# A four-layer graph network on eight cores: another static merge of two threads' programs, the second further behind the first

## The diff under test

Only ORDER changes: the order in which each engine interleaves the slots of thread 0 (`0*n`), thread 1 (`1*n`) and the weights' preparation (`w*n`). The slots themselves, their instructions and the waits in them stay as they are, and so do buffers, banks and data. In TensorE's row, thread 1 begins after 18 slots of thread 0 instead of 6, and the row ends with 69 slots of thread 1 alone (before the 26 last slots of each thread) instead of 42. The preparation's places in the rows of ScalarE, VectorE and GpSimd move too.

```diff
--- before.py
+++ after.py
@@ -84,32 +84,32 @@
 
 ORDER = dict(
     tensor="""
-        w*1 0*6 1*6 0*12 1*9 0*9 1*3 0*4 1*9 0*17 1*4 0*9 1*11 0*9 1*12 0*7 1*6 0*8 1*10 0*1 1*3 0*12 1*8 0*2 1*1 0*9
-        1*17 0*3 1*1 0*13 1*8 0*9 1*10 0*5 1*3 0*7 1*9 0*6 1*5 0*3 1*7 0*5 1*2 0*13 1*6 0*9 1*12 0*12 1*3 0*12 1*4 0*5
-        1*9 0*14 1*11 0*1 1*9 0*3 1*6 0*3 1*3 0*3 1*3 0*3 1*3 0*3 1*8 0*8 1*1 0*1 1*3 0*3 1*5 0*4 1*1 0*4 1*6 0*1 1*2
-        0*1 1*2 0*5 1*1 0*2 1*2 0*2 1*2 0*3 1*1 0*4 1*2 0*8 1*3 0*6 1*7 0*8 1*2 0*3 1*8 0*13 1*3 0*8 1*3 0*4 1*8 0*2 1*6
-        0*3 1*11 0*15 1*13 0*3 1*8 0*5 1*4 0*1 1*2 0*3 1*3 0*3 1*3 0*3 1*3 0*3 1*8 0*6 1*1 0*3 1*3 0*3 1*3 0*2 1*2 0*1
-        1*1 0*4 1*3 0*2 1*3 0*2 1*2 0*1 1*1 0*5 1*3 0*2 1*4 0*1 1*3 0*8 1*2 0*6 1*5 0*8 1*1 0*3 1*42 0*26 1*26""",
+        w*1 0*18 1*3 0*9 1*3 0*4 0*23 1*9 0*1 1*3 0*11 1*13 0*7 1*20 0*8 1*4 0*1 1*2 0*5 1*3 0*7 1*3 0*11 1*7
+        0*3 1*3 0*13 1*9 0*9 1*11 0*23 1*1 0*3 1*14 0*10 1*10 0*3 1*3 0*9 1*23 0*12 1*3 0*14 1*1 0*6 1*3 0*3 1*5
+        0*8 1*3 0*1 1*3 0*3 1*4 0*6 1*2 0*3 1*1 0*7 1*8 0*1 1*1 0*11 1*12 0*3 1*14 0*2 1*3 0*3 1*3 0*7 1*3 0*3
+        1*9 0*4 1*3 0*5 1*5 0*3 1*3 0*5 1*1 0*1 1*4 0*8 1*1 0*3 1*6 0*13 1*2 0*8 1*1 0*3 1*1 0*1 1*3 0*2 1*3 0*3
+        1*4 0*3 1*2 0*3 1*6 0*8 1*1 0*1 1*4 0*3 1*3 0*5 1*2 0*1 1*6 0*3 1*5 0*3 1*1 0*7 1*8 0*5 1*3 0*10 1*13
+        0*2 1*12 0*2 1*2 0*1 1*3 0*3 1*3 0*5 1*3 0*3 1*8 0*8 1*1 0*5 1*3 0*1 1*5 0*8 1*1 0*3 1*69 0*26 1*26""",
     scalar="""
-        0*1 w*1 0*1 1*1 w*1 1*1 0*7 w*1 1*7 w*1 0*25 w*3 0*8 1*21 w*1 0*3 1*1 w*1 1*3 0*15 w*2 0*3 1*8 w*3 0*1 1*3 w*1
-        1*9 0*11 1*3 0*3 1*3 0*6 1*4 0*1 1*17 0*5 1*3 0*12 1*9 0*10 1*9 0*11 1*3 0*9 1*4 0*1 1*17 0*8 1*6 0*9 1*6 0*3
-        1*3 0*18 1*18 0*22 1*1 0*11 1*11 0*12 1*22 0*8 1*8 0*2 1*6 0*4 1*3 0*3 1*3 0*2 1*3 0*11 1*8 0*2 1*3 0*3 1*3 0*1
-        1*2 0*1 1*1 0*1 1*2 0*1 1*1 0*1 1*2 0*8 1*3 0*3 1*1 0*2 1*1 0*1 1*2 0*6 1*7 0*16 1*16 0*24 1*8 0*11 1*16 0*12
-        1*24 0*14 1*11 0*2 1*3 0*2 1*3 0*3 1*3 0*5 1*3 0*9 1*8 0*3 1*2 0*2 1*1 0*1 1*4 0*4 1*3 0*2 1*1 0*4 1*5 0*2 1*3
-        0*1 1*2 0*6 1*7 0*16 1*40 0*34 1*34""",
+        0*1 w*1 0*1 1*1 w*1 1*1 0*28 1*4 0*4 1*3 w*1 0*11 w*5 0*9 w*1 0*10 w*1 1*25 0*11 1*8 w*1 0*3 1*3 0*3 1*9
+        w*1 0*3 1*3 0*1 1*4 w*1 1*2 0*5 1*1 0*21 1*11 0*1 1*3 w*1 0*11 1*6 0*3 1*1 0*7 1*5 0*5 w*1 0*12 1*3 0*10
+        1*18 0*8 1*9 0*3 1*21 0*39 1*15 0*6 1*4 0*8 1*8 0*10 1*3 0*18 1*22 0*5 1*11 0*1 1*6 0*6 1*3 0*5 1*3 0*4
+        1*7 0*3 1*9 0*16 1*11 0*24 1*3 0*8 1*2 0*3 1*5 0*3 1*3 0*3 1*4 0*3 1*2 0*3 1*11 0*8 1*3 0*11 1*15 0*3
+        1*1 0*17 1*24 0*6 1*11 0*3 1*3 0*2 1*3 0*2 1*3 0*5 1*3 0*3 1*7 0*16 1*69 0*34 1*34""",
     vector="""
-        w*1 0*1 w*1 0*1 1*1 w*1 1*1 0*10 w*1 1*10 0*10 w*1 0*5 1*6 w*1 1*1 0*10 w*1 1*8 0*11 1*9 w*1 1*1 0*12 w*1 1*8
-        0*6 w*1 1*3 w*4 1*9 w*2 0*9 w*1 0*4 1*6 w*1 0*5 1*3 0*1 1*13 0*8 1*5 0*3 1*1 0*9 1*11 0*9 1*9 0*13 1*6 0*6 1*16
-        0*11 1*6 0*12 1*11 0*19 1*9 0*6 1*3 0*6 1*6 0*20 1*13 0*6 1*6 0*3 1*6 0*6 1*9 0*3 1*11 0*3 1*3 0*3 1*3 0*4 1*6
-        0*9 1*3 0*2 1*3 0*3 1*3 0*3 1*3 0*3 1*6 0*5 1*1 0*1 1*2 0*3 1*3 0*8 1*5 0*5 1*1 0*7 1*3 0*10 1*3 0*1 1*5 0*5 1*1
-        0*3 1*1 0*1 1*2 0*6 1*8 0*9 1*5 0*11 1*18 0*6 1*14 0*3 1*1 0*6 1*8 0*3 1*1 0*3 1*8 0*3 1*3 0*4 1*6 0*5 1*6 0*9
-        1*3 0*3 1*3 0*3 1*3 0*6 1*6 0*3 1*3 0*4 1*1 0*4 1*10 0*5 1*1 0*7 1*3 0*11 1*4 0*5 1*2 0*1 1*3 0*2 1*3 0*1 1*8
-        0*8 1*2 0*1 1*3 0*1 1*7 0*2 1*11 0*5 1*22 0*1 1*5 0*4 1*4""",
+        0*1 w*1 0*1 w*1 1*1 w*1 1*1 0*35 1*7 w*3 0*11 1*3 w*2 1*6 w*1 0*12 1*1 0*3 1*8 0*3 1*10 0*9 1*8 0*4 1*12
+        0*6 1*3 w*1 1*3 0*11 w*4 1*3 0*18 w*1 1*13 0*13 1*6 0*26 1*8 w*1 1*3 0*9 w*1 1*18 0*10 1*10 0*3 1*3 0*5
+        1*6 0*7 w*1 0*8 1*8 0*9 1*3 0*6 1*9 0*3 1*6 0*6 1*3 0*9 1*9 0*3 1*1 0*4 1*2 0*2 1*1 0*3 1*5 0*8 1*6 0*1
+        1*1 0*3 1*9 0*3 1*11 0*3 1*3 0*2 1*3 0*8 1*3 0*4 1*6 0*2 1*3 0*3 1*3 0*7 1*6 0*11 1*4 0*8 1*2 0*7 1*4
+        0*9 1*4 0*8 1*1 0*3 1*6 0*3 1*1 0*3 1*5 0*3 1*3 0*3 1*4 0*3 1*4 0*3 1*2 0*3 1*3 0*3 1*7 0*6 1*10 0*3 1*1
+        0*4 1*5 0*5 1*3 0*3 1*1 0*3 1*6 0*3 1*9 0*4 1*11 0*2 1*6 0*4 1*3 0*9 1*3 0*7 1*6 0*11 1*3 0*5 1*3 0*1
+        1*9 0*2 1*12 0*1 1*4 0*8 1*6 0*1 1*2 0*1 1*3 0*1 1*17 0*1 1*11 0*5 1*6 0*1 1*21 0*4 1*4""",
     gpsimd="""
-        w*1 0*2 1*2 w*1 0*23 w*1 0*9 w*1 1*32 0*50 1*50 0*48 1*48 0*51 1*30 0*6 1*27 0*75 1*51 0*1 1*1 0*6 1*18 0*35 1*5
-        0*1 1*7 0*8 1*44 0*73 1*49 0*6 1*18 0*35 1*12 0*13 1*48 0*7 1*7""",
+        0*2 w*2 0*32 1*2 w*2 1*22 0*32 1*9 0*1 1*1 0*14 1*32 0*3 1*4 0*45 1*11 0*3 1*3 0*33 1*31 0*1 1*3 0*17
+        1*14 0*6 1*34 0*52 1*17 0*6 1*6 0*24 1*51 0*35 1*1 0*9 1*30 0*55 1*35 0*6 1*1 0*18 1*8 0*35 1*79 0*13
+        1*48 0*7 1*7""",
     sync="""
-        w*1 0*216 1*216 0*123 1*123 0*109 1*110 0*1""",)
+        w*1 0*216 1*216 0*123 1*123 0*109 1*109 0*1 1*1""",)
 
 
 def gnn_stack_kernel(nc, x, weights_in, feature_vecs, row_vecs, out):
```

## The program it belongs to

```python
def reference(x, adj, ...):                        # x (32, 256, 256), adj (256, 256)
    x = _layernorm(x + L0(x, adj, weight, bias))   # (adj @ x) @ W + b
    x = _layernorm(x + L1(x, adj, adj, ...))       # 3 gated recurrent steps
    x = _layernorm(x + L2(x, adj, ...))            # attention, mask added
    x = _layernorm(x + L3(x, ..., adj))            # attention, mask by where; o + ln(o)
    return x

def L1(x, in_mat, out_mat, ...):
    h = x
    for _ in range(3):
        a_in = jnp.einsum('nm,bmd->bnd', in_mat, h)
        a_out = jnp.einsum('nm,bmd->bnd', out_mat, h)
        av = jnp.concatenate([a_in, a_out], axis=-1)
        z = jax.nn.sigmoid(_lin(av, w3_w, w3_b) + _lin(h, u3_w, u3_b))
        r = jax.nn.sigmoid(_lin(av, w4_w, w4_b) + _lin(h, u3_w, u3_b))
        hv = jnp.tanh(_lin(av, w5_w, w5_b) + _lin(r * h, u5_w, u5_b))
        h = (1.0 - z) * h + z * hv
    return h

def L2(x, adj, ...):                               # 8 heads of 32
    scores = jnp.einsum('bqhd,bkhd->bhqk', q, k) / jnp.sqrt(jnp.float32(HD))
    scores = scores + (1.0 - adj)[None, None, :, :] * -1000000000.0
    attn = jax.nn.softmax(scores, axis=-1)
    out = jnp.einsum('bhqk,bkhd->bqhd', attn, v).reshape(b, n, d)
    return out @ Wo + bo
```

## Baseline

| | before |
|---|---|
| time, median of 3 | 329.36 us (329.21 to 330.12) |
| span of the profiled execution, slowest core | 308.7 us |
| spans of the 8 cores | 303.3 to 308.7 us |
| TensorE busy | 256.4 us (83%) |
| VectorE busy | 236.1 us (76%) |
| ScalarE busy | 173.9 us (56%) |
| GpSimd busy | 147.9 us (48%) |
| mean granted TensorE clock, slowest core | 0.932 of full speed |

### Profiler output for the unedited kernel

One profiled execution on the slowest core, in us unless ns is written; L12 is line 12 of the kernel. 1 busy time (PEld: TensorE's weight loads), 2 busy tenths in 40 slices (PEclk: granted clock), 3 DMA queues, 4 the chain that ended last, 5 costly groups with the idle time before them and its releaser, 6 DMA issues. The chain is left out here.

```text
span 308.7 us, 6374 instructions; the slowest of 8 cores (303.3 to 308.7 us)
## 1 busy us (share of the span) xinstructions
PE 256.4 (83%) x2324; PEld 176.1 (57%) x2324; DVE 236.1 (76%) x619; ACT 173.9 (56%) x344; POOL 147.9 (48%) x146
## 2 busy tenths in 40 slices
PE   7496899929999999998799888979989988984800
PEld 6375564416645555543648667857667767873500
DVE  2479769985364754597878998996798898999784
ACT  3424792704354555255269999945359899963100
POOL 0088634462064733356230548755050555887171
PEclk9969999998999999999989999977999999998575
DMA  6992000000000000001434300000334320000103
GB/s 169 259 360 81 3 0 0 3 1 0 2 0 0 2 0 0 2 0 35 93 85 103 91 12 2 2 1 3 78 79 101 87 71 3 2 2 1 34 1 102
DMA packets 11327, 14.44 MB, mean 47 GB/s; under 512 B 1952, under 2 KB 10144, under 8 KB 11168
## 3 DMA queue, kind: packets, MB, share of 16 engines
q1 hardware_dynamic: 11296, 14.04, 16.8%
HBM read 6.69 MB, written 1.05 MB: 25 GB/s over the span
## 5 line engine op out<-in xcount | busy, mean ns | idle before, releaser
L626 ACT ACTIVATE p_sb<-sp,s_min 128x256 f32<-128x256 f32 x128 | 57.6, 506 | 8.3 <-DVE s_min L803 8.1
L803 DVE CUSTOM_DVE_ANT_0 sp<-bank,neg_mask 128x256 f32<-128x256 f32 x128 | 48.1, 420 | 5.4 <-issue 3.8
L925 POOL TENSOR_TENSOR pt_hi<-pt,zero 128x512 f16<-128x512 f32 x24 | 25.1, 1048 | 47.1 <-ACT pt L614 47.1
L497 PE MATMUL bank<-ident,p_sb 128*128 128x128 f32 x256 | 40.3, 283 | 2.6 <-DVE pt_lo L661 2.1
L497 PEld LDWEIGHTS bank<-ident,p_sb 128*128 128x128 f32 x256 | 28.2, 143 | 4.3 <-issue 1.8
L479 PE MATMUL bank<-v_hi,pt_hi 128*128 128x33 f16 x256 | 25.4, 179 | 5.8 <-POOL pt_lo L928 3.8
L458 PE MATMUL bank<-ks,qs 96*128 96x256 f16 x128 | 24.8, 279 | 5.6 <-DVE s_min L803 4.3
L897 POOL TENSOR_TENSOR keep<-tz,hF 128x512 f32<-128x512 f32 x12 | 16.3, 1361 | 25.9 <-ACT tz L560 25.9
L928 POOL TENSOR_TENSOR pt_lo<-pt,pt_hi 128x512 f16<-128x512 f32 x24 | 27.8, 1162 | 1.6
L661 DVE TENSOR_TENSOR pt_lo<-bank,pt_hi 128x512 f16<-128x512 f32 x40 | 27.1, 684 | 1.3 <-ACT pt_hi L618 1.3
L250 PE MATMUL bank<-af_hi,W_hi 128*128 128x512 f16 x72 | 27.3, 379 | 0.0
(11 more groups left out here) (137 smaller groups left out, 704.6 us busy)
## 6 DMA issues: line engine op xcount, KB each, us to landing
raw_b<-in_weights SPq DMA_DIRECT2D x1, 2304.0 KB, 17.5
qs<-q_hi SPq DMA_DIRECT2D x32, 64.0 KB, 2.0
ks<-k_hi SPq DMA_DIRECT2D x32, 64.0 KB, 2.0
raw_a<-in_weights SPq DMA_DIRECT2D x3, 512.0 KB, 11.4
rows<-in_x SPq DMA_DIRECT2D x4, 256.0 KB, 6.1
raw_a<-in_weights SPq DMA_DIRECT2D x4, 256.0 KB, 9.6
qs<-q_lo SPq DMA_DIRECT2D x16, 64.0 KB, 2.0
ks<-k_lo SPq DMA_DIRECT2D x16, 64.0 KB, 2.0
```

The source lines that it names most:

```text
L497: last = nc.tensor.transpose(T.PT[u % 2][:, i * P:(i + 1) * P], T.p_sb[:, u % 3, j, m * P:(m + 1) * P], ident[:, :])
L626: A(T.p_sb[:, n % 3, j, :], T.sp[:, n % 3, j, :], ACT.Exp, bias=T.s_min[:, n % 3, j:j + 1], scale=-1.0).then_inc(T.S["p_exp"], 1)
L803: V.tensor_tensor_reduce(out=T.sp[:, n % 3, j, :], in0=T.SC[:, j * N:(j + 1) * N], in1=neg_mask[:, L, unit(n)[0] % KT, :], scale=1.0 / (WS ...
L925: G.tensor_tensor(hi, copy, zero[:, 0:1].to_broadcast([P, 2 * KT * P]), ALU.add).then_inc(T.S["pt_hi_pool"], 1)
```

## Forecast, written ahead of the run

ScalarE was taken to set the pace where both threads are in attention, with TensorE nearly full through most of the span. Sum: 329.4 + 5 (tail) + 3 (start) - 5 (gains) = 332.4, predicted as 332.5 us, range 321 to 343 us.

## On the chip

New time over old: 1.0267, so slower.

| | before | after |
|---|---|---|
| time, median of 6 | 328.95 us (328.0 to 330.12) | 337.79 us (337.62 to 339.19) |
| slowest core's span, profiled execution | 308.7 us | 335.8 us |
| TensorE / VectorE / ScalarE busy | 256.4 / 236.1 / 173.9 us | 286.3 / 232.7 / 177.6 us |
| mean granted TensorE clock, slowest core | 0.932 | 0.823 |

The kernel became slower by 2.7% (ratio 1.0267, 95% interval 1.0243 to 1.0291), 8.8 us.

What follows compares the result with a forecast made beforehand.

Steps and rivals of the forecast that it cites:

- The lone tail: End of attention: 9 units (two exponentials, one copy each) move from the shared part to thread 1 alone; 5 us lost.
- The failed step: Recurrent steps and two attention layers: larger distance fills TensorE's idle time, ScalarE stops being the limit; together about 5 us gained.
- The other half of the term: Recurrent steps: larger distance can fill TensorE's idle 5.6 us of 20; counted within the joint gain of about 5 us.
- The pause of 5.6 us in the recurrent steps: Between 60 and 80 us: TensorE idle 5.6 us of 20 with two threads close together; a larger distance can fill it.
- The start: Kernel start: thread 0 gets 54 slots while thread 1 gets 6, before 57 and 31; estimated 3 us lost.

Runs made afterwards that it cites:

- three joins over 48 or 60 slots: Before's and after's merges joined: before with only the longer tail, 347.1 us; before with only the new start, 339.46 us; after with the old tail, 343.03 us.

## Review

### Why the prediction was wrong

It said 332.5 us, 1% slower, from 329.4; the kernel took 337.8 us, 2.7% slower. The side was right and the loss was a third of what came: 3.1 us forecast, 8.8 measured. "At full clock" below means cores whose mean granted clock is 0.92 or more, where the kernel before has a median span of 306.45 us and the changed one 312.35 us (two cores).

**The main cause** is the larger distance in the two attention layers, which ends in 69 slots of thread 1 alone instead of 42. With this part of the change alone (the old table to slot 230 of thread 0, the new one from there) the kernel took 334.83 us against 328.88 us beside it, 5.95 of the 8.8 us; at full clock 312.95 against 306.45 us. That kernel makes the distance in one piece, by holding thread 1 back for 33 slots, and the changed kernel makes it from the start on, so the two are not the same in the first attention layer; the last layer and the tail take about as long in both (54.5 and 32.4 us in the changed kernel, 53.9 and 33.2 us in this one, on cores at 0.98 to 1.00 in the layer, and at 0.94 and 0.90 in the tail).

**The lone tail** was forecast as +5 us: 9 units leave the shared part at 1.28 us each and join the tail at 1.83 us each, -11.5 and +16.5. On a core that runs alike up to the attention in the kernel before and in the one with only this part of the change, thread 0 came 7.85 us earlier and the way from its end to thread 1's grew by 14.3 us, in sum +6.5. The mechanism was right; both sizes came out smaller, and their sum 1.5 us larger.

**The failed step is the gain of 5 us** that was set against it for two things together: the idle time of the recurrent steps would be filled, and "TensorE can use its idle 2.4 us of each 20" once thread 0's attention meets thread 1's projections instead of its attention. In attention none of it shows: with this part of the change alone the kernel lost 6.5 us at full clock, more than the tail term of 5 us by itself. Thread 0's last layer took 53.9 us where it had taken 53.75, with TensorE busy 50.6 us of 55 instead of 50.0. In the middle of that layer ScalarE did stop being the limit, 24.8 us of 31 instead of 30.0 of 32, but VectorE stood at 28.2 of 31 as it had at 28.9 of 32. The prediction had named VectorE's 18.40 us of 20 and then reckoned only with the engine above it. That VectorE is what held the layer is argued from these shares; no run made VectorE's work smaller. The other half of the term, in the recurrent steps, did come, and the start took it back (below).

**The pause of 5.6 us in the recurrent steps** was read as two threads too close together. It was VectorE's masks and biases, five instructions and 5.6 us in one piece, ahead of an operand of TensorE. Moving this one item to a place where VectorE has room, and nothing else, took the kernel to 322.99 us, 5.9 us faster than before (7.1 us at full clock). In that place the five instructions take 1.3 us. The change moves the item too, and there as well it takes about 1.3 us. So the part of the change that lies in the start and the recurrent steps had 6 to 7 us in hand.

**The start** was forecast as +3 us. The new table up to slot 180 and the old one behind it took 331.35 us against 328.88 us: 2.5 us slower, though the pause is gone in it (at full clock 305.2 against 306.45 us, 1.25 faster). Beside the kernel with only the masks moved it is 5.85 us slower at full clock (305.2 against 299.35 us). So some 6 us of the pause's gain were given back between start and slot 190, twice the 3 us forecast. Thread 1's last tanh of the recurrent steps starts at 141.0 us in the one and 135.3 us in the other, 5.7 us apart, about as much. No run tells the late start from the larger distance and from the 10 slots of catching up; that split stays open.

**The clock** was not in the sum at all. At equal clock the loss is about 6 us; the time is that of the slowest of eight cores, and 18 of the changed kernel's 48 cores were at a mean clock under 0.845 (median 335.6 us, against 332.9 us for those at 0.845 to 0.87), where of 128 cores of before 9 were. The page before the change showed clocks of 0.93 to 0.95 beside a time 20 us over its span, and that difference should have been taken as a warning that the timed executions ran at another clock than the profiled one.

The parts add up in the time: +2.5 us for the new start and recurrent steps and +5.95 us for the new attention, each measured alone, make 8.4 of the 8.8 us. At full clock they are -1.25 and +6.5 us, 5.25 of 5.9. How close the first sum comes is in part luck, since the shares of slowed cores differ from kernel to kernel.

### What to carry to other kernels

In this kernel a larger distance between two statically merged threads relieved one engine near its limit and not the others, and gained nothing in the shared part. Before such a change, add up the busy time of each engine over the shared stretch, not only of the first one, and set against the gain the slots in which the last thread runs alone at the pace of its own chain. Look for long one-off pieces of preparation that stand in an in-order engine's row ahead of an operand: here moving one such piece won 5.9 us, as much as the larger distance in attention lost. Before two spans are compared, compare their clocks; and when merges are joined for an experiment, join over few slots, where both run in long groups: three joins over 48 or 60 slots gave 339 to 347 us, more than the change itself, and could not be read.

### What the runs showed of the hardware

A third value of TensorE's granted clock, 0.81 of full speed, besides 1.00 (2.4 GHz) and 0.50 (1.2 GHz). On core 7 of the changed kernel it holds from 37.6 to 183.6 us, with TensorE busy 139 of 145 us:

```profile
38.00:183.00 145.00, 139.22 (x747) 76.02 (x745) 90.18 (x169) 67.12 (x120) 57.80 (x49) 0.81 0.05 12
272.00:302.00 30.00, 26.68 (x324) 20.79 (x321) 24.46 (x87) 21.21 (x45) 14.03 (x14) 0.81 0.19 50
```

The second row is a second stretch, on cores 6 and 7 only, in attention; such cores made the slowest of this execution. Together a core's stretches cost about 20 us of 306: in the kernel before, cores with a mean clock of 0.845 to 0.87 have a median of 326.6 us.

It does not hang on the program alone. In one execution of the kernel with the new recurrent steps and the old attention, core 1 had the stretch and core 5 did not:

```profile
core 1: 324.1 us, clock 0.863
core 4: 305.7 us, clock 0.949
core 5: 304.4 us, clock 0.947
core 6: 314.0 us, clock 0.862
core 7: 316.6 us, clock 0.853
```

Cores 0 and 1, 2 and 3, 4 and 5, 6 and 7 nearly always share the value. In this execution cores 4 and 5 of the second die were free while 6 and 7 were not; on core 6 the value 0.81 holds from 140 to 210 us and again from 220 to 262 us.

The Trainium skill, page "TensorE: Matmul & The Clock Gate", part "Part 1: The HAM clock gate", tells of such a third state: a peak-current limiter that takes a die's TensorE clock to 13/16, 81.2% of full speed. The value agrees with the 0.81 of these rows; that it takes the whole die at once does not agree with the rows above, where two cores of one die are free, and the measurement decides.

The same VectorE instruction took 0.41 us in one place and 1.49 us in another. In the kernel before, the mask instructions (128 x 512, f32) take 1.49 us each while GpSimd is busy from 58.15 to 67.2 us on that core, with no gap over 0.1 us:

```profile
61.87 1.49 DVE L1047 TENSOR_SCALAR neg_mask<-raw_b 128x512 f32<-128x512 f32 x1
63.15 1.33 POOL L902 TENSOR_TENSOR keep<-hF,keep 128x512 f32<-128x512 f32 x1
64.44 1.44 POOL L897 TENSOR_TENSOR keep<-tz,hF 128x512 f32<-128x512 f32 x1
```

With only the masks moved they take 0.41 us, and GpSimd stands idle for the 9.2 us around them:

```profile
74.15 0.41 DVE L1048 TENSOR_SCALAR neg_mask<-raw_b 128x512 f32<-128x512 f32 x1
79.89 1.30 POOL L898 TENSOR_TENSOR keep<-tz,hF 128x512 f32<-128x512 f32 x1 [9.20 <-ACT tz L561]
```

In the changed kernel they take 0.42 us at 143.42 us, with GpSimd idle as well. That GpSimd's work is the cause is not shown: the three places agree with it, and no run changed GpSimd's work alone.
